# The order of the attention's work on four engines of a macaron block

### Which function is being tuned?

```python
z_mem = lax.conv_general_dilated(zp, conv_k, ...)          # x @ W_in, then 4 taps
k_val = z_mem[..., :DIM_K].reshape(b, l, K, H)
s_raw = z_mem[..., -K:].reshape(b, l, K, 1)
log_p = jnp.clip(score_scale[None, None, :, None] * s_raw, -20.0, 20.0)
p_w = jnp.exp(log_p + log_tw)
phi = k_val[..., None] * theta
re_k = jnp.cos(phi)
im_k = jnp.sin(phi)
den = jnp.cumsum(p_w[..., 0], axis=1)
num_re = jnp.cumsum(pwb * re_k, axis=1)
num_im = jnp.cumsum(pwb * im_k, axis=1)
out_re = jnp.sum(s_re * qr + s_im * qi, axis=-1)           # s = num / den
out_im = jnp.sum(s_im * qr - s_re * qi, axis=-1)
y = jax.nn.silu((y_re + y_im).reshape(b, l, DIM_K))
return y @ W_out
x = x + attention(layernorm(x))
```

### Which lines change?

Calls change places in the loops of TensorE, ScalarE, VectorE and GpSimd; no operation is added, dropped or resized.

```diff
--- before.py
+++ after.py
@@ -1495,18 +1495,17 @@
 
                 for n in range(FIRST, LAST + 1):
                     sums(n, 0)
-                    project_memory(n + 6, 0)
                     sums(n, 1)
                     project_out(n - 3)
+                    project_memory(n + 6, 0)
                     project_memory(n + 6, 1)
+                    project_memory(n + 6, 2)
                     sums(n, 2)
-                    project_memory(n + 6, 2)
                     transposes(n)
                     weights_sum(n)
                     sums(n, 3)
                     turn_out(n, n - 1)
                     project_queries(n + 4)
-
             @block.scalar
             def _(act):
                 def copy_queries(m):
@@ -1630,32 +1629,28 @@
 
                 for n in range(FIRST, LAST + 1):
                     copy_queries(n + 3)
+                    normalise_tile(n, 0)
                     whole_turns(n + 2, 0)
                     distance(n + 1, 1)
                     sines(n + 1, 1)
-                    normalise_tile(n, 0)
-
                     whole_turns(n + 2, 1)
+                    spread(n - 4)
                     cosines(n + 1, 1)
                     octaves(n)
                     silu(n - 1)
-                    spread(n - 4)
-                    normalise_tile(n, 1)
-
                     whole_turns(n + 2, 2)
-                    high(n)
                     tangents(n)
                     copy_memory(n + 6)
+                    normalise_tile(n, 1)
+                    high(n)
                     distance(n + 2, 0)
                     normalise_tile(n, 2)
-
+                    mean(n - 3)
                     whole_turns(n + 2, 3)
-                    mean(n - 3)
+                    cosines(n + 2, 0)
                     high_out(n - 1)
                     sines(n + 2, 0)
-                    cosines(n + 2, 0)
                     normalise_tile(n, 3)
-
             @block.vector
             def _(v):
                 def product(n, j):
@@ -1770,20 +1765,17 @@
                 for n in range(FIRST, LAST + 1):
                     product(n, 0)
                     fraction(n + 2, 0)
+                    log_weights(n)
+                    product(n, 1)
                     total(n, 0)
-                    log_weights(n)
-
-                    product(n, 1)
                     add_out(n - 3)
                     fraction(n + 2, 1)
                     total(n, 1)
                     scale_down(n)
-
                     product(n, 2)
                     low_in(n)
                     fraction(n + 2, 2)
                     total(n, 2)
-
                     product(n, 3)
                     fraction(n + 2, 3)
                     total(n, 3)
@@ -1884,15 +1876,14 @@
                         g.wait_ge(p_ready, 1)
                         g.memset(pw[0][0:1, 0:K], 0.0).then_inc(first_ready, 1)
                     scores(n)
+                    normalise_sums(n - 1)
                     weigh(n + 1, 0)
-                    normalise_sums(n - 1)
+                    weights_before(n)
                     weigh(n + 1, 1)
-                    weights_before(n)
                     weigh(n + 1, 2)
                     make_turns(n + 3, 0)
                     weigh(n + 1, 3)
                     make_turns(n + 3, 1)
-
             @block.sync
             def _(sp):
                 def margins(n):
```

More of the change, by code:

```diff
@@ L1772, in _ @@
                     fraction(n + 2, 0)
-                    total(n, 0)
                     log_weights(n)
                     product(n, 1)
+                    total(n, 0)
                     add_out(n - 3)
```

### What does the profiler show before the change?

One profiled execution on the slowest core, in us unless ns is written; L12 is line 12 of the kernel. 1 busy time (PEld: TensorE's weight loads), 2 busy tenths in 40 slices (PEclk: granted clock), 3 DMA queues, 4 the chain that ended last, 5 costly groups with the idle time before them and its releaser, 6 DMA issues. The chain is left out here.

```text
span 1229.2 us, 20682 instructions
## 1 busy us (share of the span) xinstructions
PE 1012.1 (82%) x5784; PEld 802.2 (65%) x5784; DVE 913.7 (74%) x1774; ACT 735.0 (60%) x1318; POOL 759.6 (62%) x656
## 2 busy tenths in 40 slices
PE   0889969999735799999999989987588997999971
PEld 0678769999624565555665656643267886999960
DVE  6548855776591499999999989999754786666565
ACT  1355534655642778887877878778234554555562
POOL 2556513555562598888979788988244650555565
PEclk9899978999977999999999999999768997999996
DMA  5622254453450000000000000000061224444266
GB/s 174 247 78 87 87 182 131 137 147 105 148 160 3 3 2 4 2 5 2 4 2 4 2 4 2 2 2 2 6 252 66 92 75 113 146 139 139 96 209 227
DMA packets 80890, 101.09 MB, mean 82 GB/s; under 512 B 17680, under 2 KB 69136, under 8 KB 80656
## 3 DMA queue, kind: packets, MB, share of 16 engines
q1 hardware_dynamic: 66880, 63.94, 17.6%
q0 software_dynamic: 13056, 35.80, 7.8%
q10 hardware_dynamic: 848, 0.04, 0.0%
HBM read 54.30 MB, written 44.45 MB: 80 GB/s over the span
## 5 line engine op out<-in xcount | busy, mean ns | idle before, releaser
L1808 POOL TENSOR_TENSOR at_feat<-at_feat,at_p 128x1024 f32<-128x1024 f32 x132 | 251.2, 1908 | 50.4 <-DVE at_p L1751 31.6
L1400 PE MATMUL at_psS<-at_feat,at_tri 128*128 128x512 f32 x528 | 250.0, 597 | 10.6 <-DVE at_prod L1670 8.8
L1670 DVE TENSOR_TENSOR at_prod<-at_psS,at_qs 128x1024 f32<-128x1024 f32 x132 | 160.0, 1212 | 13.9 <-PE at_psS L1400 13.5
L1686 DVE TENSOR_REDUCE at_y<-at_prod 128x64 f32<-128x1024 f32 x132 | 159.4, 1208 | 0.2
L1400 PEld LDWEIGHTS at_psS<-at_feat,at_tri 128*128 128x128 f32 x528 | 94.1, 190 | 86.2 <-issue 83.3
L1818 POOL TENSOR_TENSOR at_turns<-at_kvs,theta_turns 128x1024 f32<-128x1024 f32 x66 | 130.7, 1981 | 9.2 <-ACT at_kvs L1557 9.2
L1188 POOL DMA_INDIRECT slots_y<-f1wide,f1index x72 | 69.2, 961 | 98.1 <-DVE f1index L961 45.2
L1425 PE MATMUL at_psW<-wchi,at_xh 128*128 128x288 f32 x264 | 98.6, 373 | 35.3 <-ACT at_qs L1519 32.7
L1188 POOL DMA_INDIRECT slots_y<-f2wide,f2index x72 | 69.8, 970 | 90.6 <-ACT f2wide L757 51.6
L1180 POOL DMA_INDIRECT slots_x<-f2wide,f2slot x64 | 65.8, 1028 | 59.2 <-DVE f2slot L902 26.3
L1526 ACT ACTIVATE at_psA<-at_turns 128x512 f32<-128x512 f32 x132 | 78.8, 597 | 39.1 <-DVE at_turns L1678 39.1
(11 more groups left out here) (414 smaller groups left out, 2958.3 us busy)
## 6 DMA issues: line engine op xcount, KB each, us to landing
f1wide<-slots_x SPq DMA_DIRECT2D x72, 129.0 KB
f2wide<-slots_x SPq DMA_DIRECT2D x72, 129.0 KB
x_all<-in_x SPq DMA_DIRECT2D x8, 512.0 KB, 9.1
expert_raw<-in_w1t SPq DMA_DIRECT2D x8, 512.0 KB, 6.5
expert_raw<-in_w2t SPq DMA_DIRECT2D x8, 512.0 KB, 9.5
f1y_low<-slots_y SPq DMA_DIRECT2D x16, 256.0 KB, 3.5
f1wide<-slots_y SPq DMA_DIRECT2D x16, 256.0 KB, 3.8
f2y_low<-slots_y SPq DMA_DIRECT2D x16, 256.0 KB, 4.0
```

The lines of the kernel that those rows point to most:

```text
L1400: ins = pe.matmul(psS[j % 2][:, i * GN:(i + 1) * GN], tri1[:, :], feat[n % 2][:, j * PCOLS + i * GN:j * PCOLS + (i + 1) * GN], start=True, ...
L1670: v.tensor_tensor(shape(prod[j][:, :]), shape(psS[j % 2][:, :]), q.unsqueeze(2).to_broadcast([P, 2, REP, HM]), ALU.mult).then_inc(prod_don ...
L1686: v.tensor_reduce(y[n % 2][:, j * HM:(j + 1) * HM], prod[j][:, :].rearrange("p (c g m) -> p g c m", c=2, m=M), AX.XY, ALU.add).then_inc(su ...
L1808: g.tensor_tensor(f, f, w, ALU.mult).then_inc(v_ready, 1)
```

### What were the times without the change?

| | before |
|---|---|
| median of 3 runs | 1232.9 us |
| the profiled execution | 1230.91 us |
| its span | 1229.2 us |
| TensorE matmul busy | 1012.1 us (82%) |
| VectorE busy | 913.7 us (74%) |
| GpSimd busy | 759.6 us (62%) |
| ScalarE busy | 735.0 us (60%) |

### What happened to the run time?

Run time went down by 1.7%.

| | before | after |
|---|---|---|
| median | 1231.68 us (4 runs) | 1210.31 us (4 runs, 1209.19 to 1212.61) |
| the profiled execution | 1230.91 us | 1210.51 us |
| its span | 1229.2 us | 1208.8 us |

The changed kernel is faster by 21.4 us; the ratio of the times is 0.9828, 95% interval 0.9804 to 0.9853. The forecast was 1222 us, about half of that gain.

A forecast was written before the change was run, and what follows sets the result against it. The prediction took VectorE and TensorE, nearly full together in the attention stage, as the bound, with VectorE's idling as the most recoverable. It counted 33 tiles x 0.35 us as 11 us gained, giving 1222 us, range 1208 to 1235.

The forecast's parts named there:

- The ceiling: Attention stage: the most an order of work can give back is VectorE's idling, 0.72 us a tile, some 24 us over 33 tiles.
- VectorE's two listed waits: VectorE in attention: 11.1 us before the products for sums, 6.4 us before the low half for ScalarE's copy, of 340 us.
- the discount from 0.72 to 0.35 us a tile: Attention tiles: only about 0.35 of the 0.72 us a tile was counted as gain, 11 us over 33 tiles.
- The first term: Projection in one piece before the third sums: VectorE has about 4.7 us of work, TensorE 4.3 plus sums; VectorE may wait.
- The second term: VectorE has a long tile in four (weights), TensorE an even load; two sum buffers bridge little over a microsecond.
- The cause named for the second wait: VectorE before the low half: it waits for ScalarE's copy, 6.4 us of 340 us.
- The partner move on VectorE: VectorE does its second product before the first total, which suits the second sums coming earlier; no size given.
- The way to the other side: GpSimd normalising first and ScalarE's later features make weighted features reach TensorE late, 0.3 us a tile, 1243 us; slower 0.13.

### Why was the prediction right about the direction and wrong about the size?

The measured kernel takes 1210.3 us where 1222 was forecast; 21.4 us came back, not 11. The time lies inside the range of 1208 to 1235, near its lower end.

**The main cause: TensorE's stand before the memory projection.** The queries and the memory projection share one PSUM bank, so the projection has to wait until ScalarE has copied the queries out, and in the old order the projection came right behind the first sums. TensorE stood there 32.7 us over the attention, 30 times. Its matmuls run in the order of the program, so the sums behind the projection were late and VectorE, the busiest engine (282.5 of 300 us), idled. With TensorE's loop alone changed, the memory projection behind the second sums and all other engines as before, the kernel took 1211.6 us against 1230.4. With every other engine's new order but TensorE's old one it took 1234.9 us. And with TensorE's old order, where only ScalarE's copy of the queries was moved ahead of a cosine, it took 1214.3 us: whatever removed the stand brought the gain. The Trainium skill says of this, under "Engine vs sequencer instructions" in "PSUM — Partial Sum Buffer", that TensorE's matmuls start and complete in program order; the trace agrees, as in the tile before the change the second sums waited until 625.22 us behind a projection that the copy had held until 623.94, though the product that last read their PSUM buffer had ended at 621.85:

```profile
620.64 1.21 DVE L1670 TENSOR_TENSOR at_prod<-at_psS,at_qs 128x1024 f32<-128x1024 f32 x1
...
623.94 0.37 PE L1425 MATMUL at_psW<-wchi,at_xh 128*128 128x288 f32 x1 [1.20 <-ACT at_qs L1519]
```

**The ceiling was nearly right.** VectorE's two listed waits, 17.5 us in 340 us or 24 us over 33 tiles, were taken as the most that an order can give back. The attention got 22.8 us shorter (500.1 to 477.3 us), 0.69 us a tile. The ceiling lay a little higher than the two waits: VectorE's whole idle time was 17.46 us in 300, which by the same 14.2 us a tile is 0.83 us a tile, or 27 us, and 4.91 us in 300 are still idle in the changed kernel.

**The step that failed was the discount from 0.72 to 0.35 us a tile.** It took half of the waits, some 12 us, off the gain, and had two terms without a price of their own. (33 x 0.35 is 11.6, and not the 11 that was written.)

The first term said that, with the projection in one piece ahead of the third sums, TensorE needs 4.3 us plus the sums from the second sums to the third, while VectorE has 4.7 us of work, so that VectorE would wait there. The difference had the right size: in one tile of the changed kernel TensorE took 5.74 us (643.04 to 648.78) and VectorE 4.31 us (645.44 to 649.75), 1.4 us less. What was left out is the lead. The sum counted as if the second product still started the moment its sums ended; in the changed kernel the second sums lie ready for 2.40 us in that tile, so the long piece eats 1.4 us of the lead and nothing waits.

The second term was VectorE's long tile in four, with two sum buffers held too few to bridge it. It shows in the lead, which goes through four values with the four tiles of each set of weights: 2.41, 0.65, 1.26 and 3.13 us in four tiles running. Only where it is 0.65 us does the long piece exceed it, and the third product waits some 0.75 us. So the wait that was forecast exists, but in one tile of four: all waits of the products for sums came to 4.4 us in the whole attention, 0.13 us a tile, where the discount was 0.37. TensorE waits longer for the products than before (13.5 us against 8.4), but it had gained 25.8 us from the stand (32.7 to 6.9), far more than that.

Splitting the long piece gave nothing back: with the last third of the projection left behind the third sums the kernel took 1211.9 us, against 1211.6 us with all of it ahead. The products' waits did fall, from 7.1 to 2.0 us in 340 us, but 4.2 us of waits for the high half's copy came back.

**The cause named for the second wait.** ScalarE copies the transposed input out of PSUM as a rounded high half, and VectorE then writes the low half that is left. The prediction put down 6.4 of the 17.5 us to VectorE's wait for that copy. It was not a cost of its own. With TensorE's loop alone changed it went to zero outside the filling of the pipeline, with ScalarE's order untouched; with only the first third of the projection moved 4.2 of the 6.4 us stayed, and the kernel was as fast; with TensorE's order kept and ScalarE's changed it went to zero too, but there the products waited 20.8 us instead of 11.1 in the same 340 us, and the kernel was slower. A wait of the limiting engine can move from one instruction to another while its sum is set elsewhere.

**The partner move on VectorE.** VectorE's second product ahead of the first total was said to suit TensorE's new order. It wasn't needed: without it the changed kernel took 1210.1 us against 1210.3.

**The way to the other side did not come.** GpSimd normalising first was to delay the weighted features. GpSimd did wait 31.8 us for VectorE's totals in the changed kernel, where it had waited 1.5, but its waits for the weights and the cosines fell from 31.6 and 18.6 us to 8.9 and under 1, and TensorE waited for weighted features only 0.9 us. The orders of ScalarE and GpSimd did cost a little when TensorE's stand was left: 1234.9 against 1230.4 us.

### What carries over to other kernels?

When two engines are both over 90% busy and hand work to each other through two buffers, look for the one place where the feeding engine stands idle in program order, and put in front of it work that is already free to run, or make what it waits for come earlier; here both ways gave the same. Then ask how long the handed-over data would lie ready, in every tile of the period and not in one: a long piece of other work later on costs only what exceeds that lead, here 0.75 us in one tile of four. The Trainium skill advises, in "Perfetto Trace Analysis" under "Optimization Strategy", to find the gaps of the busiest engine and what blocks it; in this case that meant following the releaser's own wait as well: the gap on VectorE, 11.1 us, named the sums, but the cause was one wait further back, TensorE's 23.0 us.

### What did the runs show that was not expected?

Of the hardware: the operations of VectorE and GpSimd took no longer under the denser load. TensorE's granted clock stayed at 1.00, its 2.4 GHz level, in the windows from 460 to 760 us with TensorE busy 292.7 of 300 us. Later in the attention it fell for a few microseconds to the 1.2 GHz level, in both kernels: before the mean was 0.83 from 810 to 820 us, with TensorE busy 8.63 of the 10 us ahead of it, and after it was 0.71 from 830 to 840 us, behind 10 us with 6.86 busy. With only the first third of the projection moved the fall came earlier, after TensorE had been busy 10.00 of every 10 us from 700 to 740 us:

```profile
730.00:740.00 10.00, 10.00 (x43) 6.48 (x42) 9.90 (x13) 8.56 (x15) 6.52 (x5) 1.00 0.01 2
740.00:750.00 10.00, 8.02 (x27) 5.00 (x26) 8.53 (x11) 6.61 (x13) 9.28 (x10) 0.83 0.01 2
```

VectorE idled 1.47 us in those 10, of 6.88 us in that kernel's 300, in one wait of a product for its sums; no run shows whether the order of the work brings the fall about. In the changed kernel VectorE was busy 295.1 and GpSimd 275.1 of the same 300 us, and over the whole attention a product took 1211 ns on average (1212 before), a weighing 1906 ns (1908 before).

Of the kernel: three of the four engines' new orders, put in without the fourth, made it slower (ratio 1.003, 1.0008 to 1.0052). Why by so much stays open. The trace shows TensorE's stand at 35.7 us, 3.0 us longer than before. VectorE's new order, with the second product ahead of the first total, is a candidate that no run separates: while the second sums are late, it leaves VectorE one total (1.21 us) less to do before it waits for them.
